# Two graph networks on one core: six gather buffers, the root one step later, and a split edge ring in the first and fifth layer

## The diff under test

The number of gather buffers (`D`) becomes 6 in a1, a2 and b3. a1 and b3 go by the `split` path: each one-hot matmul is then one fp32r instruction that multiplies the high and the low half together (256 columns), ACT copies the low half of the product out of PSUM (`low_part`), DVE writes the low half of the ring (`ring_low`), the bias is a matmul of its own, and in b3 `mix` on GpSimd adds the residual, after the gathers of its step. The root (`deviation`) moves from the end of ACT's step to the start of the next. In b3, DVE normalises two of the four tiles (`normalise_rest`).

```diff
-    turns = (G - LEAD) // PHASES
+    turns = (G - LEAD - PHASES) // PHASES
...
-    D = cv.get("ahead", 2)
+    D = cv.get("ahead", PHASES)
+    shared = cv.get("shared", 0)
...  (ScalarE)
-                for t in range(T):
+                for t in range(T - shared):
+                    if shared and t == T - shared - 1:
+                        wait(act, s_rest, g.n(1))
                     ins = act.activation(rows_out[:, s, t, :], total[:, s, t, :], ACT.Identity,
                                          scale=rstd[:, s, t:t + 1], bias=shift[:, s, t:t + 1])
...
             def step(g, p):
+                if norm and has(g, 2):
+                    deviation(g.plus(-2))
                 if split and has(g, 1):
                     low_part(g.plus(-1))
...
                 if norm and has(g, 2):
                     normalise(g.plus(-2))
-                if norm and has(g, 1):
-                    deviation(g.plus(-1))
...  (VectorE)
+            def normalise_rest(g):
+                s = g.slot(2)
+                wait(v, s_rstd, g.n(1))
+                wait(v, stored[s], g.turn(2))
+                for t in range(T - shared, T):
+                    ins = v.tensor_scalar(rows_out[:, s, t, :], total[:, s, t, :], mean_var[:, s, t, 0:1],
+                                          rstd[:, s, t:t + 1], ALU.subtract, ALU.mult)
+                ins.then_inc(s_rest.sem, 1)
...
-                if norm and has(g, 2):
-                    inverse(g.plus(-2))
                 if not is_last(g):
                     compare(g.plus(1), 0)
                 if norm and has(g, 2):
-                    offset(g.plus(-2))
+                    inverse(g.plus(-2))
                 if has(g, 1):
                     add_up(g.plus(-1))
+                if norm and has(g, 2):
+                    offset(g.plus(-2))
                 if not is_last(g):
                     compare(g.plus(1), 1)
                 if split and q is not None:
                     ring_low(q)
+                if shared and has(g, 2):
+                    normalise_rest(g.plus(-2))
                 if norm and has(g, 1):
                     moments(g.plus(-1))
                     aggregate(g.plus(-1))
...
-            dict(name="a1", h=x, out=h1, relu=False, w=1, f_out=128, turned=True, flat=x_flat, Wl=a_wl1, Wr=a_wr1, b=a_b1),
+            dict(name="a1", h=x, out=h1, relu=False, w=1, f_out=128, turned=True, flat=x_flat, split=True, Wl=a_wl1, Wr=a_wr1, b=a_b1),
...
-            dict(name="b3", h=g2, out=o2, relu=True, w=2, f_out=128, turned=False, Wl=b_wl3, Wr=b_wr3, b=b_b3,
+            dict(name="b3", h=g2, out=o2, relu=True, w=2, f_out=128, turned=False, split=True, shared=2, Wl=b_wl3, Wr=b_wr3, b=b_b3,
```

More of the change, by code:

```diff
@@ L608, in narrow_pass @@
         names = ("turned", "full", "onehot", "product", "sum", "stats", "meanvar", "std", "rstd", "shift", "normed",
-                 "index", "held", "eturned", "efull", "eproduct", "ring", "ringhi", "part", "mixed", "eps")
+                 "index", "held", "eturned", "efull", "eproduct", "ring", "ringhi", "part", "mixed", "rest", "eps")
         (s_turned, s_full, s_onehot, s_product, s_sum, s_stats, s_meanvar, s_std, s_rstd, s_shift, s_normed,
          s_index, s_held, s_eturned, s_efull, s_eproduct, s_ring, s_ringhi, s_part, s_mixed,
-         s_eps) = [pr.counter("m_" + x) for x in names]
+         s_rest, s_eps) = [pr.counter("m_" + x) for x in names]
         s_done = s_normed if norm else s_sum
@@ L882, in _ @@
             phased(pr, act, step)
+            if norm:
+                deviation(At(G - 2))
             if split:
@@ L992, in _ @@
             add_up(At(G - 1))
+            if shared:
+                normalise_rest(At(G - 2))
             if norm:
@@ L997, in _ @@
                 offset(At(G - 1))
+            if shared:
+                normalise_rest(At(G - 1))
     for n, q in zip(uses(G, R), rows_here):
@@ L1018, in narrow_pass @@
     s_held.passed(G - D + 1)
+    if shared:
+        s_rest.passed(G)
     if norm:
```

## What the kernel has to compute

```python
def sage(x, Wl, b, Wr):                       # each of the five layers
    agg = segment_sum(x[src], dst, 100000)
    cnt = segment_sum(ones(50000), dst, 100000)
    return (agg / maximum(cnt, 1)[:, None]) @ Wl + b + x @ Wr

# a1, a2 (128 -> 128 -> 128), relu between; b1, b2, b3 (128 -> 256 -> 256 -> 128), relu between
x = layernorm(x + a2(relu(a1(x))))
x = layernorm(x + b3(relu(b2(relu(b1(x))))))
```

## Where the time went without the edit

| | |
|---|---|
| time of the profiled execution, its span | 5375.3 us, 5373.6 us |
| busy: PE, DVE, ACT, POOL | 95%, 67%, 46%, 43% |
| granted TensorE clock | 0.991 |
| a1: groups in 300 us of the middle; time of one | 85.5; 3.51 us |
| a2: the same | 68.5; 4.38 us |
| b3: the same | 50; 6.00 us |
| b3, one group: root (L847), index copy (L813), four aggregates (L947) | 0.29, 0.20, 0.37 us busy |

### One profiled run, no edit

The page is one execution under the profiler, slowest core; times in us unless marked ns, Lnnn a source line. Parts: engine busy times, 40 slices in busy tenths (PEclk is TensorE's granted clock), DMA queues, the critical chain, the costliest instruction groups (busy, mean ns, idle before and its releaser), DMA issues. The chain is left out here.

```text
span 5373.6 us, 157381 instructions
## 1 busy us (share of the span) xinstructions
PE 5095.4 (95%) x43574; PEld 5029.5 (94%) x43575; DVE 3584.7 (67%) x9610; ACT 2447.5 (46%) x7058; POOL 2313.7 (43%) x2959
## 2 busy tenths in 40 slices
PE   1899998999998999999999999999999899999999
PEld 0899997999998999999999999999999899999999
DVE  4455555777777899999866666666666455555555
ACT  0222224777776333333333333333332566666666
POOL 1677774555554544444332222222221433333332
PEclk9999998999999999999999999999999999999999
DMA  1566665777776556556555555555554666666666
GB/s 28 155 186 187 189 188 160 211 208 210 206 211 193 172 195 196 196 196 196 188 166 176 176 176 176 176 176 176 176 176 163 193 219 219 217 220 217 218 219 193
DMA packets 1247569, 1006.96 MB, mean 187 GB/s; under 512 B 70406, under 2 KB 1178275, under 8 KB 1247492
## 3 DMA queue, kind: packets, MB, share of 16 engines
q1 hardware_dynamic: 1171780, 825.23, 49.5%
q0 software_dynamic: 75712, 180.76, 10.7%
HBM read 645.58 MB, written 360.13 MB: 187 GB/s over the span
## 5 line engine op out<-in xcount | busy, mean ns | idle before, releaser
L1184 PE MATMUL f_product_b<-f_ring_b,f_onehot_b 128*128 x6272 | 997.1, 281 | 0.0
L777 PE MATMUL m_product_a<-m_ring_a,m_onehot_a 128*128 x6272 | 959.1, 276 | 0.0
L1184 PEld LDWEIGHTS f_product_b<-f_ring_b,f_onehot_b 128*128 128x128 f32 x6272 | 856.2, 189 | 0.0
L777 PEld LDWEIGHTS m_product_a<-m_ring_a,m_onehot_a 128*128 128x128 f32 x6272 | 829.0, 193 | 0.0
L1240 ACT ACTIVATE f_ring_b<-f_e_product_b,t_rec_all 128x256 f32 (+1 forms) x784 | 329.5, 471 | 1008.0 <-PE f_e_product_b L1197 1008.0
L896 DVE TENSOR_TENSOR m_onehot_a<-iota_all,t_win_all 128x512 f32<-128x512 f32 x784 | 538.3, 687 | 370.6 <-PE m_product_a L777 355.9
L1178 PE MATMUL f_product_b<-b_r_all,f_t_hi_b 128*128 128x256 f32 x2352 | 723.0, 307 | 0.0
L1180 PE MATMUL f_product_b<-b_r_all,f_t_lo_b 128*128 128x256 f32 x2352 | 661.2, 281 | 0.0
L1179 PE MATMUL f_product_b<-b_r_all,f_t_hi_b 128*128 128x256 f32 x2352 | 659.6, 280 | 0.0
L772 PE MATMUL m_product_a<-a_r_all,m_t_full_a 128*128 128x128 f32 x3136 | 617.1, 279 | 2.6 <-issue 0.9
L1117 POOL TENSOR_TENSOR f_held_b<-ones_all 1x1 f32<-1x1 f32 x390 | 71.4, 183 | 1229.5 <-ACT f_e_idx_b L1222 1150.9
(11 more groups left out here) (193 smaller groups left out, 11813.4 us busy)
## 6 DMA issues: line engine op xcount, KB each, us to landing
g<-f_rows_out_b SPq DMA_DIRECT2D x392, 512.0 KB
f_rows_in_b<-g SPq DMA_DIRECT2D x196, 512.0 KB, 4.1
m_rows_in_b<-g SPq DMA_DIRECT2D x196, 512.0 KB
m_t_full_a<-in_x_flat_dram SPq DMA_DIRECT2D x196, 256.0 KB
h<-m_rows_out_a SPq DMA_DIRECT2D x196, 256.0 KB
m_rows_in_a<-h SPq DMA_DIRECT2D x196, 256.0 KB
m_res_in_a<-in_x_dram SPq DMA_DIRECT2D x196, 256.0 KB, 3.1
x<-m_rows_out_a SPq DMA_DIRECT2D x196, 256.0 KB
```

Source lines behind the costliest of these rows:

```text
L777: mm = pe.matmul(both, onehot[:, s, n, :], ring[:, bass.ds(at[n] * (C * fo), C * fo)], start=False, stop=(w == 1), skip_group_check=True)
L1184: mm = pe.matmul(to, onehot[:, s, n, :], ring[:, bass.ds(at[n] * (2 * fo) + half * fo, fo)], start=False, stop=(w == 1 and half == 1))
```

## Expected

TensorE, 95% busy, was taken to bound the kernel before; after, GpSimd limits a1 and a closed round of waits between engines limits b3. 5369 - 60 (a1) - 35 (a2) + 200 (b3) = 5475 us, between 5370 and 5550.

## On the chip

The edit cost 1.7% of the run time.

The kernel got slower: 5463.21 us (5460.2 to 5464.56) against 5369.5 us beside it, a ratio of 1.0173 with an interval from 1.0162 to 1.0184. The likeliest case of the prediction was 5475 us.

A forecast was written before the change was run, and what follows sets the result against it.

The forecast's parts named there:

- The likeliest case of the prediction: Whole kernel: 5475 us, between 5370 and 5550, with a chance of 0.72 for slower.
- a ring through GpSimd would set the fifth layer's pace: b3: root, copies, mark, gathers, residual sum and moments wait on each other; a group from 6.0 to about 7.1 us.
- Two other terms: b3, one round: mark 0.27 us; ScalarE's root 0.29, two copies of 0.58 each and index copy 0.20.
- TensorE would not be the limit there: b3: TensorE would need about 5.1 us a group instead of 6.0, less than the engines' closed round of waits.
- a ring that does not bind: b3, rival: waits looser than read, TensorE's 5.1 us a group, kernel about 5100 us; chance 0.22 for faster by over 0.2%.
- The first layer, 60 us less: a1: fewer matmul instructions make GpSimd the limit, 3.2 us a group instead of 3.51, 60 us less over 196 groups.
- The second layer, 35 us less: a2: six buffers remove TensorE's wait for gathered rows, 15.2 us of 300; about 35 us less.
- The sum: Whole kernel: 5369 - 60 - 35 + 200 = 5475 us, from a1, a2 and b3.

## Afterwards

### Why the prediction was right

The kernel became 1.7% slower because of one layer. On the split path of b3, GpSimd adds the residual only after the two gathers of its step, and the gathers wait for indices that ScalarE copies after the root, which waits for the moments of that same sum. This closed ring lets a group through every 7.3 us, where 6.0 were needed before. With the residual sum put ahead of the gathers and nothing else changed, the kernel took 5159.07 us instead of 5463.21. With the split path of b3 taken out it took 5215.86. With all four tiles normalised on ScalarE and the sum left behind the gathers it still took 5439.52, so VectorE's longer normalising is worth no more than 24 us of the loss.

- **That a ring through GpSimd would set the fifth layer's pace: right.** The prediction summed it from the old trace to 6.2 us without the residual sum, and about 7.1 us with it; the group takes 7.3. The residual sum, estimated at 0.7 to 1.3 us, measured 1.28 us, 1.86 times the 0.69 us that VectorE took for a sum of this size out of PSUM. The Trainium skill's page "GPSIMD Engine Reference", section 4.1 Engine selection, calls GpSimd about twice as slow as VectorE in elementwise work with two inputs; this trace is close to that. Two other terms were off and partly cancel: the mark takes 0.46 us on average, not 0.27, as it now often runs beside a one-hot comparison, and ScalarE's root, two copies and index copy take 1.35 us from the start of the first to the end of the last in one step of the trace, not 1.65, since their rows overlap. The layer lost 240 us where 200 were forecast (1.1 us over 196 groups would be 216).
- **That TensorE would not be the limit there: right.** With the residual sum first and all normalising on ScalarE the layer runs at 5.45 us a group and the kernel at 5119.93 us, near the 5.1 us and 5100 us that the prediction gave for a ring that does not bind; what makes up the rest of 0.35 us was not tested.
- **The first layer, 60 us less by a GpSimd limit of 3.2 us a group: right, a little small.** It measured 77 us; a group takes 3.13 us, and GpSimd's rows fill the window to the last microsecond, though no run tested that limit by taking work off GpSimd. What the prediction did not see is how much this rests on the buffers: split, but with two buffers, the layer is slower than before at 4.28 us a group, a part of it at a lower granted clock. Six buffers without the split path were not run for this layer, so the share of each stays open.
- **The second layer, 35 us less: mis-sized.** It measured 76 us. The term was taken from TensorE's wait for gathered rows before its turning matmul, 15.2 us of 300; that row itself is 0.22 us a group or 43 us over 196 groups, and the prediction gives no reason for 35. The row also sees only part of the lost time, as a matmul counts as busy until its modelled end. The idle time in front of the weight loads, 27.2 us of 300 before and 3.2 after, comes to 0.35 us a group or 69 us, most of the 76. The six buffers are the cause: with the root and VectorE's order put back and six buffers kept the layer took 778.8 us instead of 852.9. With the root moved but two buffers it took 825.6, so the move is worth 27 us with two buffers and only 2 with six.
- **The sum held since two errors met:** 58 us too little gain in the first and second layer, 40 us too little loss in the fifth. That the total came within 12 us of 5475 is luck in the sizes; that the fifth layer's ring outweighs the two gains is what the prediction had right.

A second reading of the profile would have been wrong. The costliest new row in b3 is VectorE's normalising, 1169 ns a tile and 2.26 us a group. Taking it off VectorE gave only 24 us: the time came back as a wait of the moments for the residual sum.

### What to carry to other kernels

Follow each new dependence round the whole step before counting what an engine saves: when work in step g waits on another engine whose own queue waits on step g-1, the lengths on that ring add up, whatever the engines' busy shares, and more buffers do not help while the index is still taken in the same step: the fifth layer took 1411 us with two buffers and 1401 with six. On an in-order queue, put work that others wait for ahead of work that has slack; here moving one sum ahead of two gathers was worth 304 us. And a long instruction on the chain can be a wait in disguise, as the normalising was here (333 ns at its shortest, 2104 at its longest): compare its shortest with its longest execution before moving it.

### What the runs showed of the hardware that was not expected

A VectorE instruction stretched sixfold beside a GpSimd one. The tiles and their durations (min, median, max in ns) in b3 of the kernel after, 4600 to 4900 us:

```profile
L971 DVE TENSOR_SCALAR m_rows_out_b<-m_total_b,m_mean_var_b,m_rstd_b x82: 333/340/2104, 4602.4 to 4897.3; 128x128 f32<-128x128 f32 x82
...
L702 POOL TENSOR_TENSOR m_total_b<-m_total_b,m_res_in_b x41: 1272/1284/1294, 4603.0 to 4898.0; 128x512 f32<-128x512 f32 x41
```

and of the kernel with the residual sum ahead of the gathers:

```profile
L971 DVE TENSOR_SCALAR m_rows_out_b<-m_total_b,m_mean_var_b,m_rstd_b x106: 335/341/583, 4600.4 to 4896.3; 128x128 f32<-128x128 f32 x106
...
L702 POOL TENSOR_TENSOR m_total_b<-m_total_b,m_res_in_b x53: 1714/1720/1731, 4603.8 to 4899.5; 128x512 f32<-128x512 f32 x53
```

In the first, one normalising of each pair lasts about 2 us and the other 0.34. In the second, beside a gather, none goes over 583 ns, so the rows point to the residual sum as what holds it up, not the gathers. It also goes the other way: the residual sum takes 1283 ns with VectorE idle (in the kernel with all four tiles normalised on ScalarE) and 1720 beside VectorE's comparison, and GpSimd's mark 183 ns alone and about 700 beside one.

The Trainium skill's page "SBUF — State Buffer", section "Who interferes with whom", says that VectorE and GpSimd share a pair of SBUF ports as an exclusive lock, which some VectorE instructions take, `tensor_scalar` among them where its operands allow, and that whichever issues first blocks the other. The stretched durations agree with a lock. The order does not, as the profile draws it: in one step of the trace the first normalising takes 0.34 us, the second starts at 4705.30 us and lasts 2.01, and the residual sum starts only at 4705.94, when the second would long have ended at its usual 0.34 us. GpSimd's spans in the profile are rough, and no run here settles when the lock was taken.

The first layer with the split path and two buffers, 4.28 us a group against 3.51 before the change, stays partly open as well: that GpSimd and TensorE wait for each other in turn is in the rows, but why the split path lengthens that round (ScalarE's copy of the low half now stands ahead of the index copy) was only argued, and the share of the lower granted clock (0.90 to 0.96 in that window) was not measured.
